# Self attention of a perceiver block: projections of the normalised rows as three products of high and low parts, another order of work on four engines, six buffers single instead of double

## The chip, the cores and the metric

One core of one Trainium2 chip. The metric is the device time of one execution in microseconds (us), median of several runs. The engines are named as the profile names them: PE (TensorE, the matrix engine), DVE (VectorE), ACT (ScalarE), POOL (GpSimd) and SP (SyncE, which here only issues DMAs).

## The reference

128 sequences of 32 rows of 256 values go through three sub-layers, each added to its input. What matters here is the second one, a self attention with eight heads over the 32 rows of a sequence:

```python
x = x + _L0_xattn_ref(_layernorm(x), ctx_1024, ctx_1024, w_q, w_kv, w_concat)
a = _layernorm(x)
Q = einsum('bsh,nhd->bnsd', a, Wq) + bq      # K and V likewise
qq = einsum('bnsd,ndq->bnsq', Q, Wc2q) + bc2q   # kq likewise from K
fid = einsum('bnsq,bntq->bnst', qq, kq) / maximum(|qq| * |kq|, 1e-8)
qw = fid * (1.0 + 0.1 * sin(fid * pi))
cw = einsum('bnsd,bntd->bnst', Q, K) / sqrt(32)
attn = softmax(0.5 * qw + 0.5 * cw) @ V @ Wo + bo
x1 = _layernorm(a + attn) * g1 + beta1       # then a small feed forward on x1
x = x + ...
x = x + _L0_ffn_ref(x, ...)                  # 16 experts and a shared one
```

## The kernel before

The program runs five phases one after the other, with a barrier between them: the cross attention (`phase_attend`), the self attention (`phase_blocks`), two short ones, and the experts. Only `phase_blocks` is touched. It takes the 4096 rows in 16 **blocks** of 256 rows (`N2 = 16`, two halves `j` of 128 rows). Each engine runs its own hand-written loop `for i in range(N2 + LAST)`; in loop `i` it does the early steps for block `i` and later steps for blocks `i-1` to `i-4`. Semaphores order the engines, and buffers are rings indexed by `i % 2`. The order inside each loop is the order of the calls in the code, and an engine that waits holds back all that stands behind it.

The path of a block through the engines, with the names used below:

- SP: `load(i)` fetches the block's input rows `x_c`, `store(i)` writes `x1_b` to memory. SP's loop is `store(i)`, then `load(i + 2)`, so the load of a block stands behind the store of the block two before it.
- PE `turn_an` and `attend` (the last product of the cross attention, lines 739 and 748); DVE `residual` (L1072) adds `x_c` and gives `x1`; DVE `statistics` (L1078, L1082) gives its mean and variance.
- POOL `deviation1` (L682, L684) turns the variance into `rstd`; DVE `normalise` (L1090) gives the normalised rows `a`; PE `turn_a` (L756) transposes them into `turn_ps`, ACT `a_out` (L956) copies them to `a_t`.
- From `a_t` PE makes `to_qubits` (L802), `values` (L778), `keys` (L761) and, one loop later, `queries` (L769). These are float32 products of 128x128 weights with 256 columns, 14 of them for a block, and each one shows as two matmuls in the trace.
- POOL `keep` (L690) makes `a_bo = a + bo`, POOL `residual_shifted` (L702) makes `x1_b = x1 + beta2`, which `store` writes out.
- For block `i-1`: PE `spread_norms` (L830), `dots` (L822), `plain` (L845); DVE `scale`, `fidelity`, `bound`, `finish`, `maxima` and then `lessen`, with ACT's `curve` (sine) between them. For `i-2`: ACT `exp`, DVE `totals`, `probabilities`, `turn_probs`, PE `weigh` (L860). For `i-3`: PE `output` (L872), DVE `residual2`, `statistics2` (L1181, L1185), POOL `deviation2` (L694, L696), then DVE `centre` and `shift` (L1193, L1200). For `i-4`: PE `turn_v1` and `qubits`.

POOL's loop before is `deviation1(i)`, `residual_shifted(i-1)`, `deviation2(i-3)`, `keep(i)`.

## Time and profile before

| | us |
|---|---|
| median of 3 runs | 2055.7 |
| lowest and highest run | 2047.47, 2063.12 |
| the profiled execution, whole | 2053.32 |
| its span in the profile | 2051.5 |

| engine | busy us (share of the span) | instructions |
|---|---|---|
| PE | 1932.0 (94%) | 15672 |
| DVE | 1279.3 (62%) | 3130 |
| ACT | 775.6 (38%) | 1382 |
| POOL | 336.1 (16%) | 617 |

The span falls into the cross attention (to about 425 us), the self attention (425 to 772 us), two short phases (to about 890 us) and the experts (to the end). The page's chain that ended last is PE work of the experts for 56% of the span; it stops there because each phase begins behind a barrier. How long the self attention takes has to be read from that stretch alone. Its 16 blocks show in the trace as a pattern that repeats about every 19 us. Times are from the start of the span.

### The profile page before, as it was taken

How to read it: one execution, taken by the hardware profiler on the slowest of the kernel's cores; microseconds unless marked ns; L12 is line 12 of the kernel's file. 1: busy time of each engine (PE TensorE's matmuls, PEld its weight loads, DVE VectorE, ACT ScalarE, POOL GpSimd, SP SyncE). 2: the span in 40 equal slices, each digit the busy share in tenths (PEclk: the TensorE clock that was granted, in tenths of full speed). 3: DMA queues.
4: the chain of work that ended last, by engine and by line, in shares of the span. 5: the costliest groups of instructions: out<-in, count | busy, mean ns of one | idle time of the engine just before them, and what ended most of it. 6: DMA issues, size and time to landing. Idle time of an engine off the chain costs nothing.

```text
span 2051.5 us, 40761 instructions
## 1 busy us (share of the span) xinstructions
PE 1932.0 (94%) x15672; PEld 1503.8 (73%) x15672; DVE 1279.3 (62%) x3130; ACT 775.6 (38%) x1382; POOL 336.1 (16%) x617
## 2 busy tenths in 40 slices
PE   4899989889999986889999999999999999999998
PEld 2444444357777764568888888888888888888887
DVE  4877877726877867965555555555555555555554
ACT  2666666625555533432222222222222222222222
POOL 4555555211222213410000000000000000000000
PEclk9999999978999985579999999999999999999999
DMA  5554554110110102100000000000000000000002
GB/s 174 157 153 145 156 164 141 30 55 23 33 33 23 33 13 77 37 16 17 16 16 1 16 16 16 1 17 16 16 1 16 16 16 1 16 16 1 1 11 73
DMA packets 68367, 91.33 MB, mean 45 GB/s; under 512 B 10448, under 2 KB 44368, under 8 KB 67920
## 3 DMA queue, kind: packets, MB, share of 16 engines
q1 hardware_dynamic: 46672, 50.85, 8.4%
q10 hardware_dynamic: 21504, 37.88, 5.7%
q8 instruction: 126, 2.06, 0.4%
q14 instruction: 65, 0.53, 0.1%
HBM read 73.59 MB, written 14.73 MB: 43 GB/s over the span
## 4 chain that ended last, share of the span: by engine, by line
PE 56%; issue 0%; DVE 0%; DVEq 0%
PE y_ps L1672 19%; PE gate_ps L1657 19%; PE up_ps L1657 19%; DVE q_all L1739 0%; DVEq L1630 0%
## 5 line engine op out<-in xcount | busy, mean ns | idle before, releaser
L1697 ACT ACTIVATE silu<-gate_ps 128x512 f32<-128x512 f32 x272 | 162.4, 597 | 843.9 <-PE gate_ps L1657 843.9
L1723 DVE TENSOR_TENSOR h<-up_ps,silu 128x512 f32<-128x512 f32 x272 | 188.0, 691 | 452.2 <-PE up_ps L1657 452.2
L1672 PE MATMUL y_ps<-w_hi,h_hi 128*128 128x256 f32 x1088 | 307.6, 283 | 1.6 <-issue 1.6
L1672 PE MATMUL y_ps<-w_lo,h_hi 128*128 128x256 f32 x1088 | 307.4, 283 | 0.0
L1672 PE MATMUL y_ps<-w_hi,h_lo 128*128 128x256 f32 x1088 | 307.4, 282 | 0.0
L1739 DVE SCALAR_TENSOR_TENSOR q_all<-y_ps,comb_all,q_all 128x256 f32<-128x256 f32 x544 | 237.8, 478 | 73.1 <-PE y_ps L1672 72.2
L490 DVE TENSOR_REDUCE top<-s_ps 128x1 f32<-128x257 f32 x512 | 196.6, 414 | 74.9 <-PE s_ps L240 73.8
L1672 PEld LDWEIGHTS y_ps<-w_hi,h_hi 128*128 128x128 f32 x1088 | 207.7, 191 | 7.7 <-issue 1.8
L1672 PEld LDWEIGHTS y_ps<-w_lo,h_hi 128*128 128x128 f32 x1088 | 207.4, 191 | 6.7
L1672 PEld LDWEIGHTS y_ps<-w_hi,h_lo 128*128 128x128 f32 x1088 | 208.1, 191 | 0.0
L359 ACT ACTIVATE probs<-t_ps 128x512 f32<-128x512 f32 x256 | 153.7, 604 | 83.2 <-PE t_ps L249 78.0
L1730 DVE TENSOR_TENSOR h_lo<-h,h_hi 128x512 fp32r<-128x512 f32 x272 | 185.1, 681 | 0.0
L1657 PE MATMUL gate_ps<-c_hi,w_hi 128*128 128x512 f32 x544 | 170.4, 394 | 3.2 <-PEq L54 3.2
L1657 PE MATMUL gate_ps<-c_hi,w_lo 128*128 128x512 f32 x544 | 172.0, 398 | 0.0
L1657 PE MATMUL gate_ps<-c_lo,w_hi 128*128 128x512 f32 x544 | 171.7, 397 | 0.0
L1657 PE MATMUL up_ps<-c_lo,w_hi 128*128 128x512 f32 x544 | 171.5, 397 | 0.0
L1657 PE MATMUL up_ps<-c_hi,w_lo 128*128 128x512 f32 x544 | 171.0, 396 | 0.0
L1657 PE MATMUL up_ps<-c_hi,w_hi 128*128 128x512 f32 x544 | 169.4, 392 | 0.0
L1691 ACT CAST h_hi<-h 128x512 fp32r<-128x512 f32 x272 | 166.2, 611 | 1.0 <-DVE h L1723 1.0
L240 PEld LDWEIGHTS s_ps<-k_stack,q_stack 128*128 128x128 bf16 x512 | 41.7, 98 | 117.4 <-DVE top L490 85.0
L240 PE MATMUL s_ps<-k_stack,q_stack 128*128 128x257 bf16 x512 | 111.9, 280 | 14.8 <-DVE top L490 9.2
L1657 PEld LDWEIGHTS gate_ps<-c_lo,w_hi 128*128 128x128 f32 x544 | 103.1, 189 | 24.6
(224 smaller groups left out, 3065.0 us busy)
## 6 DMA issues: line engine op xcount, KB each, us to landing
ctx_sb<-in_ctx_t ACTq DMA_DIRECT2D x32, 1028.0 KB, 6.6
raw<-in_experts SPq DMA_DIRECT2D x17, 768.0 KB, 4.2
parts_scratch<-kv_parts SPq DMA_DIRECT2D x96, 64.5 KB
k_stack<-parts_scratch SPq DMA_DIRECT2D x64, 96.8 KB
x_sb<-in_x ACTq DMA_DIRECT2D x32, 128.0 KB, 2.8
x_c<-in_x SPq DMA_DIRECT2D x16, 256.0 KB, 2.9
x_scratch<-x_b SPq DMA_DIRECT2D x16, 256.0 KB, 2.2
x_f<-x_scratch SPq DMA_DIRECT2D x16, 256.0 KB, 2.6
```

Of the source, the lines that this page charges most:

```text
L240: nc.tensor.matmul(s_ps[:, n % SB, 0:KEYS], q_stack[:, g % QR, b, 4 * blk:4 * blk + 4, :].rearrange("p h t -> p (h t)"), k_stack[:, g % KR ...
L359: nc.scalar.activation(probs[:, g % 2, b, c, :], t_ps[:, n % 2, :], ACT.Exp).then_inc(s["exp_out"], 1)
L490: nc.vector.tensor_reduce(top[:, b, blk:blk + 1], s_ps[:, n % SB, 0:KEYS], AX, ALU.max).then_inc(s["top_out"], 1)
L1657: mm = nc.tensor.matmul(ps[u % 2][:], wp[:, e % 2, which, k, inner], t[cp][:, k, span], start=(i == 0), stop=(i == len(terms) - 1))
L1672: mm = nc.tensor.matmul(y_ps[j % 2][:, c, :], hp[:, 2 * (j % 2) + half, P * c:P * (c + 1)], wp[:, e % 2, 2, half, :], start=(i == 0), stop ...
L1691: nc.scalar.copy(h_hi[:, u % 4], h[:, u % 2]).then_inc(s["hi_out"], 1)
L1697: nc.scalar.activation(silu[:, u % 2], gate_ps[u % 2][:], ACT.Silu).then_inc(s["silu_out"], 1)
L1723: nc.vector.tensor_tensor(h[:, u % 2], up_ps[u % 2][:], silu[:, u % 2], ALU.mult).then_inc(s["h_out"], 1)
L1730: nc.vector.tensor_tensor(h_lo[:, u % 4], h[:, u % 2], h_hi[:, u % 4].bitcast(F32), ALU.subtract).then_inc(s["lo_out"], 1)
L1739: nc.vector.scalar_tensor_tensor(t["y_all"][:, g, :], y_ps[j % 2][:, c, :], t["comb_all"][:, g, e:e + 1], t["y_all"][:, g, :], ALU.mult, A ...
```

## The change

Three things are done at once, all in `phase_blocks`.

1. **High and low parts.** `a_t` is replaced by `a_hi` (the values rounded to float32r, a form that a matmul takes in one pass) and `a_lo` (the rest). ACT writes `a_hi`; DVE has a new step `a_low` that subtracts it from `turn_ps`. The weights are split the same way once, in loop 0 (`parts_out` on ACT, `parts_rest` on DVE, `bits_out` on DVE). Each of the 14 products becomes three, high by high, low by high and high by low, 42 matmuls for a block.
2. **Orders.** The calls in the loops of PE, ACT, DVE and POOL stand in another order. SP's loop is as it was.
3. **Single buffers.** `scaled`, `fid`, `logit`, `probs_c`, `u` and `un` lose their second copy; six waits for the reader of the block before are added.

```diff
                 def keys(i, m):
-                    for k in range(KT):
-                        mm = nc.tensor.matmul(x1_k_ps[:, D * m:D * (m + 1)], loads["wk_self"][:, k, P * m:P * (m + 1)], a_t[:, i % 2, k, :],
-                                              start=(k == 0), stop=(k == KT - 1))
+                    high, low = parts["wk_self"]
+                    terms = [(wp, ap, k) for wp, ap in ((high, a_hi), (low, a_hi), (high, a_lo)) for k in range(KT)]
+                    for z, (wp, ap, k) in enumerate(terms):
+                        mm = nc.tensor.matmul(x1_k_ps[:, D * m:D * (m + 1)], wp[:, k, P * m:P * (m + 1)], ap[:, i % 2, k, :],
+                                              start=(z == 0), stop=(z == len(terms) - 1))
                     mm.then_inc(s["k_sum"], 1)
...
+                def parts_out():
+                    for n, (high, low) in parts.items():
+                        nc.scalar.copy(high[:], loads[n][:]).then_inc(s["parts_hi_out"], 1)
...
+                def parts_rest():
+                    for z, (n, (high, low)) in enumerate(parts.items()):
+                        dve.wait_ge(s["parts_hi_out"], z + 1)
+                        nc.vector.tensor_tensor(low[:], loads[n][:], high[:].bitcast(F32), ALU.subtract).then_inc(s["parts_lo_out"], 1)
+
+                def a_low(i):
+                    dve.wait_ge(s["a_hi_out"], i + 1)
+                    if i >= 2:
+                        dve.wait_ge(s["q_sum"], 2 * (i - 1))
+                    nc.vector.tensor_tensor(a_lo[:, i % 2].rearrange("p k n -> p (k n)"), turn_ps[:], a_hi[:, i % 2].bitcast(F32).rearrange("p k n -> p (k n)"),
+                                            ALU.subtract).then_inc(s["a_lo_out"], 1)
...
                 for i in range(N2 + LAST):
+                    if in_range(i - 2):
+                        residual_shifted(i - 2)
                     if in_range(i):
                         deviation1(i)
-                    if in_range(i - 1):
-                        residual_shifted(i - 1)
                     if in_range(i - 3):
                         deviation2(i - 3)
                     if in_range(i):
```

POOL in the middle of the phase, before; one loop is six rows, here from `deviation1` on (`x1_b` is `residual_shifted`, `a_bo` is `keep`).

```order
L682 TENSOR_TENSOR var_eps_c<-mean_var_c,eps 128x2 [waits aggr_c]
L684 TENSOR_TENSOR rstd_c<-var_eps_c,half 128x2 [waits eps_added_c]
L702 TENSOR_TENSOR x1_b<-x1,beta2_f 128x512 [waits x1_stored0,x1_out_c]
L694 TENSOR_TENSOR var_eps_e<-mean_var_e,eps 128x2 [waits aggr2_c]
L696 TENSOR_TENSOR rstd_e<-var_eps_e,half 128x2 [waits eps_added2_c]
L690 TENSOR_TENSOR a_bo<-a,bo_c 128x512 [waits u_out_c,a_out_c]
```

And the same loop of the changed kernel.

```order
L685 TENSOR_TENSOR var_eps_c<-mean_var_c,eps 128x2 [waits aggr_c]
L687 TENSOR_TENSOR rstd_c<-var_eps_c,half 128x2 [waits eps_added_c]
L697 TENSOR_TENSOR var_eps_e<-mean_var_e,eps 128x2 [waits aggr2_c]
L699 TENSOR_TENSOR rstd_e<-var_eps_e,half 128x2 [waits eps_added2_c]
L693 TENSOR_TENSOR a_bo<-a,bo_c 128x512 [waits u_out_c,a_out_c]
L705 TENSOR_TENSOR x1_b<-x1,beta2_f 128x512 [waits x1_stored1,x1_out_c]
```

`x1_b` of block `i` stood in loop `i+1`, behind `deviation1(i+1)`; it now stands at the head of loop `i+2`, behind `deviation2(i-2)` and `keep(i+1)`.

DVE before, from the step `totals` to `norms_out` of one loop (`u` is `residual2`, `stats_e` and `mean_var_e` are `statistics2`, `ck_blocks` is `spread_keys`).

```order
L1155 TENSOR_REDUCE total<-weight 128x16 [waits weight_out_c]
L1132 TENSOR_SCALAR bounded<-fid 128x512 [waits sine_out_c,fid_out_c]
L1175 TENSOR_TENSOR u<-u_qm_ps,a_bo 128x512 [waits a_bo_out_c,u_sum_c]
L1159 RECIPROCAL inverse<-total 128x16 [waits total_out_c]
L1162 TENSOR_TENSOR probs_c<-weight,inverse 128x512 [waits inverse_out_c]
L1169 STREAM_TRANSPOSE probs_t<-probs_c 128x512 [waits att_sum_c,probs_out_c]
L1181 BN_STATS stats_e<-u 128x6 [waits u_out_c]
L1181 BN_STATS stats_e<-u 128x6
L1183 MEMSET pause_cv 128x1 [waits stat2_c]
L1185 BN_AGGR mean_var_e<-stats_e 128x2 x2
L1098 TENSOR_TENSOR ck_blocks<-cq,mask_c_c 64x1024 [waits dots_sum_c,cq_out_c]
L1205 TENSOR_TENSOR qm_all<-u_qm_ps,b_m 128x16 [waits qm_sum_c]
```

DVE of the changed kernel, from `turn_probs` to the second step of the next loop.

```order
L1212 STREAM_TRANSPOSE probs_t<-probs_c 128x512 [waits att_sum_c,probs_out_c]
L1174 SCALAR_TENSOR_TENSOR sine<-sine,fid 128x512 [waits sine_out_c]
L1180 SCALAR_TENSOR_TENSOR logit<-sine,plain_ps 128x512 [waits top_out_c,less_out_c,plain_sum_c,curved_out_c]
L1185 TENSOR_REDUCE top_c<-logit 128x16 [waits logit_out_c]
L1226 BN_STATS stats_e<-u 128x6 [waits u_out_c]
L1226 BN_STATS stats_e<-u 128x6
L1228 MEMSET pause_cv 128x1 [waits stat2_c]
L1230 BN_AGGR mean_var_e<-stats_e 128x2 x2
L1136 TENSOR_SCALAR n<-n_ps 128x32 [waits n2_sum_c]
L1250 TENSOR_TENSOR qm_all<-u_qm_ps,b_m 128x16 [waits qm_sum_c]
L1131 TENSOR_TENSOR ck_blocks<-cq,mask_c_c 64x1024 [waits dots_sum_c,cq_out_c]
L1191 TENSOR_TENSOR less<-logit,top_c 128x512 [waits weight_out_c,top_out_c]
```

`statistics2` moved behind `finish` and `maxima` (sine, logit, top), and `spread_keys` moved to the end of the loop, where `lessen` of the next loop follows it.

SP of the changed kernel, where the rows are the same as before but for their line numbers.

```order
L664 DMA x1_scratch<-x1_b 128x2x256 [waits x1_b_out_c]
L660 DMA x_c<-in_x 128x2x256 [waits x1_out_c]
L664 DMA x1_scratch<-x1_b 128x2x256 [waits x1_b_out_c]
L660 DMA x_c<-in_x 128x2x256 [waits x1_out_c]
L664 DMA x1_scratch<-x1_b 128x2x256 [waits x1_b_out_c]
```

Each load stands behind a store, which waits for an `x1_b`; nothing moved in this queue.

## Rows read from the trace of the kernel before

**Rows 1.** Windows of the phase: start:end length, then busy us per engine, PEclk, DMA.
```profile
425.28:493.40 68.12, 64.47 (x681) 54.13 (x682) 27.24 (x60) 25.75 (x44) 9.08 (x11) 0.72 0.15 50
493.40:719.43 226.03, 220.26 (x4285) 173.79 (x4284) 181.75 (x407) 126.59 (x215) 61.89 (x72) 1.00 0.10 31
719.43:772.13 52.70, 45.47 (x852) 33.70 (x850) 34.78 (x84) 17.86 (x29) 10.13 (x13) 0.82 0.04 12
535.54:554.47 18.93, 18.45 (x360) 14.58 (x359) 15.17 (x35) 10.60 (x18) 5.12 (x6) 1.00 0.11 30
```

**Rows 2.** Timeline of PE, one period: start us, us, line, out<-in, count [idle before].
```profile
536.80 1.13 PE L802 MATMUL c_dots_ps<-a_t,w_bits 128*128 128x256 f32 x4
...
539.50 0.51 PE L810 MATMUL n_ps<-mask,squares 128*128 128x16 f32 x4
...
540.75 1.97 PE L761 MATMUL x_k_ps<-a_t,wk_self_c 128*128 128x256 f32 x8
542.66 1.00 PE L860 MATMUL att_r_v_ps<-probs_t,v 32*32 32x32 f32 x64
...
545.12 1.99 PE L769 MATMUL vt_q_ps<-a_t,wq_self_c 128*128 128x256 f32 x8
546.95 1.89 PE L748 MATMUL x_k_ps<-w_concat_c,an_t 128*128 128x256 f32 x8
548.67 1.02 PE L830 MATMUL att_r_v_ps<-spread,same_c 128*128 128x512 f32 x2
...
553.78 0.66 PE L756 MATMUL turn_ps<-ident,a 128*128 128x128 f32 x4
```

**Rows 3.** Timeline of PE in the experts: first of 12 matmuls, and what follows.
```profile
1499.73 0.28 PE L1672 MATMUL y_ps<-w_hi,h_hi 128*128 128x256 f32 x1
...
1501.17 0.63 PE L1657 MATMUL gate_ps<-c_hi,w_hi 128*128 128x512 f32 x2
```

**Rows 4.** Timeline of DVE in the self attention, several places.
```profile
436.06 0.73 DVE L1090 TENSOR_SCALAR a<-x,mean_var_c,rstd_c 128x256 f32<-128x256 f32 x2
...
537.54 0.71 DVE L1181 BATCH_NORM_STATS2 stats_e<-u 128x6 f32<-128x256 f32 x2
...
539.33 1.22 DVE L1098 TENSOR_TENSOR ck_blocks<-cq,mask_c_c 64x1024 f32<-64x1024 f32 x1 [0.80 <-ACT cq L984]
...
543.85 0.63 DVE L1150 TENSOR_TENSOR less<-logit,top_c 128x512 f32<-128x512 f32 x1
...
548.87 0.69 DVE L1072 TENSOR_TENSOR x<-x_k_ps,x_c 128x512 f32<-128x512 f32 x1 [2.22 <-PE x_k_ps L748]
...
550.55 0.66 DVE L1119 TENSOR_TENSOR scaled<-att_r_v_ps,inv 128x512 f32<-128x512 f32 x1
551.25 0.69 DVE L1125 SCALAR_TENSOR_TENSOR fid<-scaled,c_dots_ps 128x512 f32<-128x512 f32 x1
551.85 1.54 DVE L1090 TENSOR_SCALAR a<-x,mean_var_c,rstd_c 128x256 f32<-128x256 f32 x2
```

**Rows 5.** Timeline of ACT: the copy of the turned rows in the same period.
```profile
554.47 0.58 ACT L956 COPY a_t<-turn_ps 128x512 f32<-128x512 f32 x1 [5.70 <-PE turn_ps L756]
```

**Rows 6.** Timeline of POOL in the self attention, four operations of three periods.
```profile
502.08 1.23 POOL L694 TENSOR_TENSOR var_eps_e<-mean_var_e,eps 128x2 f32<-128x2 f32 x1 [4.63 <-DVE mean_var_e L1185]
...
538.61 0.20 POOL L694 TENSOR_TENSOR var_eps_e<-mean_var_e,eps 128x2 f32<-128x2 f32 x1 [4.63 <-DVE mean_var_e L1185]
...
539.55 2.13 POOL L690 TENSOR_TENSOR a_bo<-a,bo_c 128x512 f32<-128x512 f32 x1
...
551.65 1.26 POOL L702 TENSOR_TENSOR x_b<-x,beta_f 128x512 f32<-128x512 f32 x1
```

**Rows 7.** Timeline of SP's DMA queue, one pair, and the load's summary.
```profile
552.95 0.37 SPq L661 DMA_DIRECT2D x_scratch<-x_b  x1
553.36 0.47 SPq L657 DMA_DIRECT2D x_c<-in_x  x1
...
x_c<-in_x SPq DMA_DIRECT2D x16, 256.0 KB, 2.9
```

More of the change, by code:

```diff
@@ L590, in phase_blocks @@
         a_bo = sb("a_bo", [P, 4, 2, D])
-        a_t = sb("a_t", [P, 2, KT, 2 * P])
+        a_hi = sb("a_hi", [P, 2, KT, 2 * P], F32R)
+        a_lo = sb("a_lo", [P, 2, KT, 2 * P], F32R)
+        parts = {n: (sb(n + "_hi", [P, KT, D], F32R), sb(n + "_lo", [P, KT, D], F32R)) for n in ("wq_self", "wk_self", "wv_self")}
         qk = sb("qk", [P, 2, KT, 2, 2 * P])
         v = sb("v", [P, 3, 2, D])
-        w_bits = sb("w_bits", [P, KT, P])
+        bits_hi = sb("bits_hi", [P, KT, P], F32R)
+        bits_lo = sb("bits_lo", [P, KT, P], F32R)
         b_bits = sb("b_bits", [P, 1])
@@ L767, in queries @@
                         pe.wait_ge(s["v_t_out"], i - 3)
-                    for k in range(KT):
-                        mm = nc.tensor.matmul(vt_q_ps[:, D * m:D * (m + 1)], loads["wq_self"][:, k, P * m:P * (m + 1)], a_t[:, i % 2, k, :],
-                                              start=(k == 0), stop=(k == KT - 1))
+                    high, low = parts["wq_self"]
+                    terms = [(wp, ap, k) for wp, ap in ((high, a_hi), (low, a_hi), (high, a_lo)) for k in range(KT)]
+                    for z, (wp, ap, k) in enumerate(terms):
+                        mm = nc.tensor.matmul(vt_q_ps[:, D * m:D * (m + 1)], wp[:, k, P * m:P * (m + 1)], ap[:, i % 2, k, :],
+                                              start=(z == 0), stop=(z == len(terms) - 1))
                     mm.then_inc(s["q_sum"], 1)
@@ L775, in values @@
                         pe.wait_ge(s["scaled_out"], i)
+                    high, low = parts["wv_self"]
+                    terms = [(wp, ap, k) for wp, ap in ((high, a_hi), (low, a_hi), (high, a_lo)) for k in range(KT)]
                     for j in range(2):
-                        for k in range(KT):
-                            mm = nc.tensor.matmul(att_r_v_ps[:, D * j:D * (j + 1)], a_t[:, i % 2, k, P * j:P * (j + 1)], loads["wv_self"][:, k, :],
-                                                  start=(k == 0), stop=(k == KT - 1))
+                        for z, (wp, ap, k) in enumerate(terms):
+                            mm = nc.tensor.matmul(att_r_v_ps[:, D * j:D * (j + 1)], ap[:, i % 2, k, P * j:P * (j + 1)], wp[:, k, :],
+                                                  start=(z == 0), stop=(z == len(terms) - 1))
                     mm.then_inc(s["v_sum"], 1)
@@ L799, in to_qubits @@
                     else:
-                        pe.wait_ge(s["bits_out"], 3)
-                    for k in range(KT):
-                        mm = nc.tensor.matmul(c_dots_ps[:, 0:2 * P], w_bits[:, k, :], a_t[:, i % 2, k, :], start=(k == 0), stop=(k == KT - 1))
+                        pe.wait_ge(s["bits_out"], 4)
+                        pe.wait_ge(s["parts_lo_out"], 3)
+                    terms = [(wp, ap, k) for wp, ap in ((bits_hi, a_hi), (bits_lo, a_hi), (bits_hi, a_lo)) for k in range(KT)]
+                    for z, (wp, ap, k) in enumerate(terms):
+                        mm = nc.tensor.matmul(c_dots_ps[:, 0:2 * P], wp[:, k, :], ap[:, i % 2, k, :], start=(z == 0), stop=(z == len(terms) - 1))
                     mm.then_inc(s["c_sum"], 1)
@@ L896, in _ @@
                         turn_an(i)
+                    if in_range(i - 1):
+                        queries(i - 1, 0)
+                        queries(i - 1, 1)
                     if in_range(i - 3):
@@ L937, in _ @@
                     if in_range(i):
+                        norms(i)
                         keys(i, 0)
@@ L1225, in _ @@
                         scale(i - 1)
-                        fidelity(i - 1)
+                    if in_range(i - 2):
+                        totals(i - 2)
                     if in_range(i):
@@ L1230, in _ @@
                         fold_out()
+                    if in_range(i - 1):
+                        fidelity(i - 1)
+                        bound(i - 1)
+                    if in_range(i):
+                        a_low(i)
                     if in_range(i - 2):
-                        totals(i - 2)
-                    if in_range(i - 1):
-                        bound(i - 1)
+                        probabilities(i - 2)
                     if in_range(i - 3):
@@ L1237, in _ @@
                     if in_range(i - 2):
-                        probabilities(i - 2)
                         turn_probs(i - 2)
+                    if in_range(i - 1):
+                        finish(i - 1)
+                        maxima(i - 1)
                     if in_range(i - 3):
@@ L1242, in _ @@
                     if in_range(i):
-                        spread_keys(i)
+                        norms_out(i)
+                    if i == N2 + 1:
+                        fold_back_out()
                     if in_range(i - 4):
@@ L1246, in _ @@
                     if in_range(i):
-                        norms_out(i)
-                    if in_range(i - 1):
-                        finish(i - 1)
-                        maxima(i - 1)
-                    if i == N2 + 1:
-                        fold_back_out()
+                        spread_keys(i)
 def flat(ap):
```

116 lines of the change are left out of this document (65 added, 51 removed).

## The prediction

> **What bounds the kernel now.** I read the phase's windows first. In the middle stretch of the self attention, from `residual` of block 3 (493.40) to that of block 15 (719.43), PE works for 220.3 of 226.0 us at a granted clock of 1.00, DVE for 182, ACT for 127, POOL for 62 [rows 1]. That is 12 periods of 18.84 us on the mean, 18.93 in most of them. PE's timeline of one period then shows no idle time ahead of any of its operations [rows 2]: PE is the bound, and nothing else waits long for anything but PE (DVE's `residual` stands idle 2.22 us for `attend` [rows 4], ACT's copy 5.70 us for the transposes [rows 5]). The first stretch (68 us, clock 0.72) holds the start and loops 0 to 2, the last one (53 us) the drain [rows 1]. The phases before and after are not touched, and each starts behind a barrier, so what this stretch gains or loses moves the end by the same amount.
>
> **What PE saves.** Before, for a block: `to_qubits` and `values` last from 536.80 to 539.50, 2.70 us; `keys` 540.75 to 542.66, 1.91; `queries` 545.12 to 546.95, 1.83 [rows 2]. Together 6.44 us for 14 products. After, there are 42 matmuls of 128x128 with 256 columns in float32r. The experts run that very form: 12 of them from 1499.73 to 1501.17, 0.12 us each [rows 3], so 42 take 5.04. PE saves 1.40 us a block, and its own work in a period falls from 18.93 to 17.5. If PE stayed the bound, 12 periods would take 210 us, 16 less than now.
>
> **What DVE and ACT get.** `a_low` is a 128x512 subtraction with one operand in PSUM, as `residual` is: 0.69 [rows 4]. ACT's cast stands for its copy, 0.58 [rows 5]. DVE had 18.93 - 15.17 = 3.8 us free in a period [rows 1], so as mere busy time this fits. The casts and subtractions of the weights in loop 0 (three each, about 0.6 and 0.7) lie in the time in which DVE waits for the first `attend`; I cost them at nothing (uncovered: 3 us, once). `bits_lo` adds about 0.45 to the first `normalise`. The six waits of the single buffers are for readers that stand earlier in the same loop of DVE, or that PE or ACT finished half a period ago: nothing.
>
> **What POOL's new order does.** SP's loop is unchanged: the load for block i+2 stands behind the store of block i, which waits for `x1_b` of block i. Before, POOL made `x1_b` of a block right behind the `deviation1` of the next (551.65), and the load went out at 553.36 [rows 6, 7], some 14 us ahead of the `residual` that needs it. Now `x1_b` of block i stands at the head of loop i+2, behind `keep(i+1)`, which stands behind `deviation2(i-2)`; and this waits for `statistics2`, which DVE now does late in its loop, behind `finish` and `maxima`. So the load of block i+2 is issued in the very loop whose `residual(i+2)` reads it. That closes a ring with exactly one turn a period: residual, DVE's loop, `statistics2`, POOL, store, load, next residual. Its length is a lower bound of the period.
>
> Its length, counted from the start of `residual`. DVE reaches `scale` at 1.68 (548.87 to 550.55). Operations of this size start 0.60 apart, or 0.70 if one needs the last (551.85 - 551.25, 551.25 - 550.55) [rows 4]. After `scale` and `totals`, `normalise` starts at 2.88 and takes 0.73 (as at 436.06; the 1.54 at 551.85 lay beside POOL's `x1_b`, which is gone from there) [rows 4, 6]: 3.61. `turn_a` to the ACT copy takes 0.69 (553.78 to 554.47), the cast 0.58 [rows 2, 5], two hand-overs 0.1: `a_low` starts at about 4.98; `fidelity` and `bound` fit in between. Then `a_low`, `inverse` (about 0.3), `probs`, `residual2`, `turn_probs`, two dependent steps of `finish` and `maxima`: 5 x 0.60 + 0.3 + 2 x 0.70 = 4.7, so `statistics2` starts at 9.68. From there to `deviation2` on POOL 1.07 (537.54 to 538.61), from it to `keep` 0.94 (to 539.55) [rows 4, 6]: 11.69. `keep` and `x1_b` are the same form, 1.26 undisturbed [rows 6]: 14.2. From the end of `x1_b` (552.91) to the issue of the load 0.45, landing 2.9 us later [rows 7]: **17.6 us**, if nothing disturbs POOL. That is already a little over PE's 17.5.
>
> It will be disturbed. POOL's `keep` took 2.13 instead of 1.26 where DVE's `spread_keys` (two SBUF inputs) ran beside it, and `deviation2`'s small first step 1.23 instead of 0.20 where it started just behind one [rows 4, 6]. In the new order `spread_keys` stands right behind `statistics2`, and `lessen`, `spread_out`, `centre` and `shift` follow it without a break. If POOL's `deviation2` gets in first, only `keep` waits, 0.87: the ring is 18.5. If `spread_keys` is first, `deviation2` waits 1.03 and `x1_b` waits once behind an operation like `lessen`, 0.63 [rows 4]: 19.3. I take the middle, 18.9; 12 periods make 226.8 against 226.0, +0.8. The gain of PE goes into waiting at `turn_a`.
>
> The GPSIMD Engine Reference of the Trainium skill (section "Key points") says that GpSimd shares its SBUF interfaces with VectorE and contends with instructions of two SBUF inputs. The trace agrees, with the 2.13 above; by the page alone every one of the five DVE steps named could hold POOL, which is the third rival. DMA: Bandwidth & Descriptors of the Trainium skill (section "Anatomy of one DMA") puts a transfer at about 2.0 us plus bytes over 436 GB/s, an estimate of 2.6 us for these 256 KB; by it the ring would be 0.3 shorter and the whole 3.6 us faster. The row has 2.9 and the sum goes by it.
>
> **Start and drain.** The ring does not bind yet in the first three loops, since `deviation2` begins in loop 3. There PE saves three times 1.40 us, more where its clock is low (0.72 [rows 1]), say 5.2; 0.45 (`bits_lo`) and 0.7 (`a_low` of block 0, which nothing hides) come off: -4. At the other end, `turn_a` of block 15 no longer waits for PE: it starts 3.7 us behind `residual` instead of 4.91 (548.87 to 553.78) [rows 2, 4], and the products of block 15 save 1.4: -2.6, say -3.
>
> **Sum.** +0.8 - 4 - 3 = -6 us. The profiled execution took 2053.3 us (span 2051.5), 2.4 under the median of 2055.7; from the median the sum gives about 2050.
>
> **The rivals.**
> - *PE stays the bound.* The ring needs only be 0.1 shorter than the undisturbed sum, and some of its steps might overlap better. For it: DVE's order lets several operations start under 0.6 apart, and the landing can be faster. Against: it needs POOL undisturbed, which the rows speak against. 12 x 17.5 - 226.0 - 7 = -23: 2033 us. Chance 0.2.
> - *POOL waits every time* behind a DVE step: `deviation2` 1.03, `keep` and `x1_b` 0.63 each, 17.6 + 2.3 = 19.9: 12 x 19.9 - 226.0 - 7 = +6: 2062 us. Chance 0.18.
> - *Slower: the clock of TensorE falls.* With the ring, PE stands idle at `turn_a` for about 1.4 us in each period, among small matmuls. In the first stretch, where PE had idle stretches and small matmuls, the granted clock was 0.72 on the mean, between the levels of 1.2 and 2.4 GHz [rows 1]. PE has 1.4 us of slack at a ring of 18.9; at half clock for 3 us it is used up, and from there PE decides again. With a clock of 0.8 in the middle, PE's 17.5 become 21.9: 12 x 21.9 - 226.0 - 7 = +30: 2086 us. Against: the middle stretch held 1.00 throughout [rows 1]. Chance 0.1.
> - *Forecast*, the ring at 18.3 to 19.5: 2042 to 2057 us, chance 0.52.
>
> **Numbers.** 2050 us; the range takes in the first two rivals, and at its upper end 5 us more for a period or two at the low clock: 2033 to 2067. This kernel's measurement can tell about 1% (20.6 us) from no change. Faster by more needs all of PE's gain and a little more: half of the first rival, 0.11. Slower by more needs the clock: 0.09. The rest, 0.80, is within 1%, both signs in it.
>
> **What would show it.** Right: in the middle, periods of 18.5 to 19.3; `residual` waits for the DMA `x_c` and not for `attend`; PE idles 1 to 2 us before `turn_a`; the load is issued some 3 us ahead of the residual; 42 matmuls take 5.0 us. Wrong: periods of 17.5 without idle time on PE (the ring was over-counted), `keep` and `x1_b` at 1.26 each, or float32r products 0.12 us apart not reached because the weights change with each one.

## The result, and the profile after

| | before | changed |
|---|---|---|
| median of 20 runs each | 2056.18 us | 2063.84 us |
| lowest and highest | 2047.47, 2064.18 | 2056.36, 2080.35 |
| profiled execution, whole | 2053.32 | 2070.99 |
| its span | 2051.5 | 2069.2 |

The changed kernel is slower by a ratio of 1.004 (95% interval 1.0021 to 1.006). The forecast was 2050 us, 6 us faster; the time lies inside the range of 2033 to 2067, but on the other side of the kernel before, by 7.7 us. The difference is within 1% (20.6 us), to which the prediction gave a chance of 0.80, and clear of the noise.

The first line of the page, busy time of each engine (share of the span), answers to the table of before. PE has 174 matmul records more and 4 us less to do.

```profile
PE 1927.9 (93%) x15846; PEld 1515.7 (73%) x15896; DVE 1300.9 (63%) x3150; ACT 782.0 (38%) x1385; POOL 341.9 (17%) x617
```

The windows answer to [rows 1]: start:end length, then busy us of PE, PE's weight loads, DVE, ACT and POOL, the granted clock, the DMA share and GB/s. The first row ends at `residual` of block 3, the second at that of block 15, and the third is one quiet period in the middle.

```profile
431.80:493.14 61.34, 55.45 (x726) 48.33 (x730) 31.45 (x68) 26.57 (x46) 9.32 (x11) 0.78 0.18 56
493.14:729.19 236.05, 221.54 (x4519) 183.55 (x4518) 198.38 (x420) 131.33 (x217) 67.77 (x72) 0.95 0.10 29
570.20:589.34 19.14, 18.85 (x409) 15.04 (x410) 16.56 (x36) 11.22 (x19) 5.69 (x6) 1.00 0.11 30
```

Counted on the same marks (first `turn_an`, `residual` 3, `residual` 15, first step of the next phase), the phase went like this. The changed kernel was profiled twice, the second time as one of the experiments below.

| | start | middle | drain | phase |
|---|---|---|---|---|
| before | 68.08 | 226.03 | 53.41 | 347.5 |
| forecast, change | -4 | +0.8 | -3 | -6 |
| changed, first profile | 61.30 | 236.05 | 60.96 | 358.3 |
| changed, second profile | 63.51 | 236.14 | 53.90 | 353.6 |

So the middle is 10 us longer, the start is shorter by 5 to 7, and the drain is longer by 0.5 or by 7.5. That is +6.0 us in the second profile, near the difference of the medians, and +10.8 in the first. A further 6.5 us by which the first profile differs from before lies ahead of the phase, in code that was not touched (its start lay between 423 and 436 us over all kernels of this study).

The ring can be read off one period. DVE's timeline from `a_low` to the next `residual` (start us, us, engine, line, operation; in brackets the idle time ahead of it and what ended it):

```profile
575.16 0.69 DVE L1123 TENSOR_TENSOR a_lo<-turn_ps,a_hi 128x512 fp32r<-128x512 f32 x1 [0.31 <-ACT a_hi L968]
...
579.88 0.74 DVE L1226 BATCH_NORM_STATS2 stats_e<-u 128x6 f32<-128x256 f32 x2
...
581.10 1.22 DVE L1131 TENSOR_TENSOR ck_blocks<-cq,mask_c_c 64x1024 f32<-64x1024 f32 x1
582.35 0.69 DVE L1191 TENSOR_TENSOR less<-logit,top_c 128x512 f32<-128x512 f32 x1
...
583.34 1.40 DVE L1147 TENSOR_TENSOR spread<-inv,ident_s_c 128x512 f32<-128x512 f32 x1
584.66 1.89 DVE L1238 SCALAR_TENSOR_TENSOR un<-u,mean_var_e,g_c 128x256 f32<-128x256 f32 x2
586.65 0.88 DVE L1245 SCALAR_TENSOR_TENSOR q_all<-un,rstd_e,beta_c 128x256 f32<-128x256 f32 x2
589.34 0.69 DVE L1093 TENSOR_TENSOR x<-x_k_ps,x_c 128x512 f32<-128x512 f32 x1 [1.81 <-issue]
```

POOL's timeline of the same period, where [rows 6] had `x_b` long before these:

```profile
580.99 0.20 POOL L697 TENSOR_TENSOR var_eps_e<-mean_var_e,eps 128x2 f32<-128x2 f32 x1 [7.97 <-DVE mean_var_e L1230]
581.26 1.61 POOL L699 TENSOR_TENSOR rstd_e<-var_eps_e,half 128x2 f32<-128x2 f32 x1
582.84 1.34 POOL L693 TENSOR_TENSOR a_bo<-a,bo_c 128x512 f32<-128x512 f32 x1
584.14 1.72 POOL L705 TENSOR_TENSOR x_b<-x,beta_f 128x512 f32<-128x512 f32 x1
```

SP's queue, the store and the load behind it (against [rows 7]):

```profile
585.89 0.37 SPq L664 DMA_DIRECT2D x_scratch<-x_b  x1
586.30 0.47 SPq L660 DMA_DIRECT2D x_c<-in_x  x1
```

The load of this block is issued at 586.30 and its `residual` starts at 589.34, 3.04 us later and 1.81 us after DVE was ready. The view names no engine for that wait ("issue"), and `attend` had ended (it started at 585.34 and took 2.00). What it waits for is the load, whose landing in this period is 3.0 us. Before, the same load was issued some 14 us ahead.

The view of the tile `x_c` lists what ended the idle time ahead of `residual`, and how the landings spread. After:

```profile
its engine sat idle before it (us, times) until:
  issue: 17.6, 8
  PE x_k_ps L752: 14.1, 8
...
DMA to landing us min/median/max: 2.7/3.1/4.6
```

The same view of before, in which all 16 waits were for `attend`:

```profile
  PE x_k_ps L748: 41.4, 16
...
DMA to landing us min/median/max: 2.6/2.9/5.1
```

After, the view puts 8 of the 16 waits down to `attend`, and that is too many: `residual` waits for `attend` and for the load, and the view names one. The rows of block 7, load, `attend` and `residual`, show it:

```profile
567.05 0.66 SPq L660 DMA_DIRECT2D x_c<-in_x  x1
```

```profile
567.56 2.00 PE L752 MATMUL x_k_ps<-w_concat_c,an_t 128*128 128x256 f32 x8
```

```profile
570.20 0.69 DVE L1093 TENSOR_TENSOR x<-x_k_ps,x_c 128x512 f32<-128x512 f32 x1 [1.26 <-PE x_k_ps L752]
```

`attend` ended at 569.56, and the load landed 3.1 us behind its issue, at 570.15. Read block by block like this, 11 of the 12 `residual` of the middle start 0.03 to 0.12 us behind the landing of their load, with `attend` ended 0.5 us or more before. Only that of block 14 waited for `attend`.

The spread of the landings was there before. Of the 12 loads of the middle then, read one by one, four landed in 4.2, 4.3, 4.3 and 5.1 us, and their mean was 3.43 against a median of 3.0 (2.9 over all 16). Nobody waited for them.

PE's timeline of the changed kernel has the products in their new form (each row two matmuls), and what follows them:

```profile
576.34 0.50 PE L814 MATMUL c_dots_ps<-a_hi,bits_hi 128*128 128x256 f32 x2
...
578.59 0.95 PE L902 MATMUL u_qm_ps<-w_m,v_t 128*128 128x8 f32 x8
...
579.85 0.48 PE L767 MATMUL x_k_ps<-a_hi,wk_self_hi 128*128 128x256 f32 x2
580.17 0.40 PE L767 MATMUL x_k_ps<-a_hi,wk_self_lo 128*128 128x256 f32 x2
580.40 0.40 PE L767 MATMUL x_k_ps<-a_lo,wk_self_hi 128*128 128x256 f32 x2
...
581.45 1.01 PE L872 MATMUL att_r_v_ps<-probs_t,v 32*32 32x32 f32 x64
```

`to_qubits` and `values` last from 576.34 to 578.59 (2.25 us), `keys` from 579.85 to 581.45 (1.60), and `queries` the same 1.60: 5.45 us a block instead of 6.44.

PE waits at `turn_a`, but not in every period. Three `turn_a` in a row, of blocks 6, 7 and 8, with the first product behind that of block 6:

```profile
554.69 0.66 PE L760 MATMUL turn_ps<-ident,a 128*128 128x128 f32 x4 [1.22 <-DVE a L1111]
...
557.38 0.80 PE L814 MATMUL c_dots_ps<-a_hi,bits_hi 128*128 128x256 f32 x2
...
573.84 0.66 PE L760 MATMUL turn_ps<-ident,a 128*128 128x128 f32 x4
...
592.98 0.66 PE L760 MATMUL turn_ps<-ident,a 128*128 128x128 f32 x4 [1.24 <-DVE a L1111]
```

The window behind the wait of block 6 has a granted clock of 0.50, the lower of the two levels (1.2 GHz):

```profile
557.38:560.10 2.72, 2.72 (x18) 2.72 (x13) 2.68 (x5) 1.57 (x4) 0.00 (x0) 0.50 0.00 0
```

PE works off the same matmuls 1.37 us later there than in the period behind it (`keys` starts 7.38 us behind `turn_a` at 562.07, against 6.01 at 579.85). That is about as long as it would have waited next, so `turn_a` of block 7 has no wait. Of the seven waits at `turn_a` in the middle (1.08 to 2.52 us), six had such a fall in the rest of their period, which shows as a clock of 0.91 or 0.92 for that period (0.83 once); behind the seventh, at 592.98, the clock stayed at 1.00, as it did in all five periods without a wait. While the load is what `residual` waits for, the fall costs nothing: the period from 551.04 to 570.20 has a clock of 0.91 and is 19.16 us long.

### The profile page after: what moved, and what is told of

Read it like the earlier page. It is cut to its first block, busy times and chain, and to the rows that moved or that the text cites. A ratio compares the mean times of both kernels' runs of the same rounds, so it can differ in the third digit from the quotient of the medians.

```text
span 2069.2 us, 41272 instructions
## 1 busy us (share of the span) xinstructions
PE 1927.9 (93%) x15846; PEld 1515.7 (73%) x15896; DVE 1300.9 (63%) x3150; ACT 782.0 (38%) x1385; POOL 341.9 (17%) x617
## 4 chain that ended last, share of the span: by engine, by line
PE 56%; issue 0%; DVE 0%; DVEq 0%
PE y_ps L1719 19%; PE gate_ps L1704 18%; PE up_ps L1704 18%; DVE q_all L1786 0%; DVEq L1677 0%
## 5 line engine op out<-in xcount | busy, mean ns | idle before, releaser
L240 PE MATMUL s_ps<-k_stack,q_stack 128*128 128x257 bf16 x512 | 112.3, 281 | 17.3 <-DVE top L490 9.6
```

What stands on the lines that cost most here:

```text
L240: nc.tensor.matmul(s_ps[:, n % SB, 0:KEYS], q_stack[:, g % QR, b, 4 * blk:4 * blk + 4, :].rearrange("p h t -> p (h t)"), k_stack[:, g % KR ...
```

## Experiments

Every kernel was measured together with the kernel before, and the ratio is to that. Start, middle and drain are read from its profile at the marks of the table above. "Period" is the distance of two `residual` in the middle.

**1. The load ahead of the store.** In SP's loop of the changed kernel, two calls are swapped.

```diff
                 for i in range(N2):
-                    store(i)
                     if in_range(i + 2):
                         load(i + 2)
+                    store(i)
```

> The changed kernel, with only SP's loop altered: load(i + 2) is issued ahead of store(i), so it no longer waits for x1_b. Theory A (the ring residual, statistics2, POOL, store, load, residual sets the period): the ring loses its DMA part (0.45 + 3 us), falls to about 16 us and PE decides; middle periods 17.5 to 17.7 instead of 19.15 to 20.8, residual waits for attend, granted clock of the middle 1.00; time about 2064 - 25 (middle) - 7 (drain, whose low clock began in such a wait) = 2032 us, plus or minus 6. Theory B (the longer path turn_a, a_hi, a_lo, to_qubits is what holds PE, and the late load only coincides): no change, 2064 plus or minus 4. Theory C (the float32r products load the array less and the clock falls for that, wait or no wait): the middle keeps a clock of 0.95, about 2055.

Measured: 2034.23 us (4 runs) against 2059.28, ratio 0.9872 (0.9839 to 0.9905). Start, middle, drain: 63.4, 211.7, 51.0; ten periods of 17.68 in a row. The window of one period; the `residual` at its end has no idle time ahead of it:

```profile
577.89:595.57 17.68, 17.39 (x380) 14.53 (x376) 16.48 (x37) 10.94 (x19) 5.69 (x6) 1.00 0.11 32
```

The same `residual` on DVE's timeline:

```profile
595.57 0.68 DVE L1093 TENSOR_TENSOR x<-x_k_ps,x_c 128x512 f32<-128x512 f32 x1
```

It follows that all 24 us of the middle between this kernel and the changed one hang on one edge, the load behind the store. POOL and DVE get in each other's way here as before (`spread` 1.40, `un` 1.88), and it costs nothing. PE is the bound again. The clock stands at 1.00 in all twelve periods. This version is 1.3% faster than the kernel before and faster than the changed one; it has the lowest median of the study, though the interval of experiment 2 overlaps its own.

**2. `statistics2` early again.** The other end of the ring, on DVE.

```diff
+                    if in_range(i - 3):
+                        statistics2(i - 3)
                     if in_range(i - 1):
                         finish(i - 1)
                         maxima(i - 1)
-                    if in_range(i - 3):
-                        statistics2(i - 3)
```

> The changed kernel with DVE's statistics2 back ahead of finish and maxima, the load still behind the store. Theory A: the ring is shorter by finish and maxima, 2.0 us, 19.15 - 2.0 = 17.1 us, under PE's 17.5: middle periods about 17.6, clock near 1.00, time about 2035 us (2030 to 2042). Theory B: no change, 2064. If the contention of POOL with spread_keys grows because both now start elsewhere, the ring is 17.1 to 18.5 and the time up to 2050.

Measured: 2036.81 us (4 runs) against 2059.28, ratio 0.988 (0.9842 to 0.9918); middle 218.7. Eight periods are between 17.3 and 17.9, the others 18.3 to 21.6 (the longest at a clock of 0.76, with `residual` waiting for `attend`). Here the ring is about as long as PE's own period, so a load that lands on time costs nothing and a late one does. The `residual` of this period of 19.01 us waited for a load of 4.9, as the DMA view of the same period says (issues, KB, us to landing):

```profile
595.21 0.69 DVE L1093 TENSOR_TENSOR x<-x_k_ps,x_c 128x512 f32<-128x512 f32 x1 [2.13 <-issue]
```

```profile
x_c<-in_x SPq DMA_DIRECT2D x1, 256.0 KB, 4.9
```

**3. POOL's old order in the changed kernel.**

```diff
                 for i in range(N2 + LAST):
-                    if in_range(i - 2):
-                        residual_shifted(i - 2)
                     if in_range(i):
                         deviation1(i)
+                    if in_range(i - 1):
+                        residual_shifted(i - 1)
```

> The changed kernel with POOL's loop in the order of before (x1_b right behind deviation1, a loop earlier). Theory A: the load goes out about 3.3 us behind residual, some 11 us ahead of its use; the ring is gone, PE decides: periods 17.7 to 17.9 (normalise is held by x1_b again, 1.54 instead of 0.73 us, which may cost PE 0.1), time about 2035 us (2030 to 2040). If POOL's order only shifts the wait to another place: 2050 or more.

Measured: 2042.53 us (5 runs) against 2055.53, ratio 0.9929 (0.9898 to 0.996); middle 216.2, eleven periods of 18.09 to 18.11. The loads stand 13.6 us ahead of their `residual` again. One of them landed as late as 4.8 us, and the period in which it did is 18.11 like the others: the same lateness that cost 1.3 us in experiment 2 costs nothing here. The period is 0.4 us longer than in experiment 1, and the time above the 2030 to 2040 expected: `normalise`, beside `x1_b` again, takes 1.67 us instead of 0.74, and PE waits 0.2 us at `turn_a` in each period. The timeline of DVE at the end of that period, and the DMA view of the load in it:

```profile
648.25 0.69 DVE L1093 TENSOR_TENSOR x<-x_k_ps,x_c 128x512 f32<-128x512 f32 x1 [0.83 <-PE x_k_ps L752]
```

```profile
x_c<-in_x SPq DMA_DIRECT2D x1, 256.0 KB, 4.8
```

**4. POOL's new order in the kernel before**, the same edit the other way round.

```diff
                 for i in range(N2 + LAST):
+                    if in_range(i - 2):
+                        residual_shifted(i - 2)
                     if in_range(i):
                         deviation1(i)
-                    if in_range(i - 1):
-                        residual_shifted(i - 1)
```

> The kernel before with only POOL's loop in the new order (x1_b at the head of the loop, one loop later). Theory A (a ring, whose length is a sum): with DVE's old order statistics2 starts 7.6 us behind residual instead of 9.7 to 9.9 and there is no a_low, so the ring is 7.6 + 1.07 + 0.94 + 2.13 + 1.26 + 0.45 + 2.9 = 16.4 us, below PE's 18.93: no change, 2056 plus or minus 4, though the load is now issued only some 3 us ahead of the residual that reads it. Theory D (POOL's new order is bad by itself): slower by 5 us or more.

Measured: 2057.19 us (10 runs) against 2059.28, ratio 0.9987 (0.9968 to 1.0006); middle 226.3, periods 18.93. The load is now issued 6.22 us ahead of its `residual`, more than the 3 us I had thought, and `residual` waits for `attend` as before:

```profile
588.77 0.69 DVE L1072 TENSOR_TENSOR x<-x_k_ps,x_c 128x512 f32<-128x512 f32 x1 [1.68 <-PE x_k_ps L748]
```

So POOL's order alone is harmless; with before's place of `statistics2` the ring is 3.2 us shorter than PE's period. Experiment 2 shows that the ring also needs the late `statistics2`. Whether the two orders together would close it without the products was not tested (the 19.14 us of the changed ring, with `a_low` in it, is more than 18.93).

**5. Two more reductions in the ring**, in the changed kernel and in that of experiment 1, between `maxima` and `statistics2`.

```diff
                         maxima(i - 1)
+                        for z in range(2):
+                            nc.vector.tensor_reduce(pad[:, z], logit[:], AX, ALU.max)
                     if in_range(i - 3):
                         statistics2(i - 3)
```

> The changed kernel with two more DVE reductions of 128x512 (0.69 us each, starts 0.60 apart) between maxima and statistics2, results unused. Theory A (statistics2 lies on the ring): every middle period longer by 1.2 to 1.4 us, 20.3 to 20.5; 12 of them, about +15: 2079 us. If DVE is not on the path: 2064.

> The same two reductions in the kernel whose load is issued ahead of the store. Theory A: no ring through the load there; DVE had about 1 us free in a period of 17.68 (it never waited before residual, though, so little of it may be left): the same two operations cost 0 to 0.5 us a period, 2034 to 2040 us. If they cost 1.2 us a period here too, DVE itself is the bound of that kernel (2049) and the pair says nothing of the ring.

Measured: in the changed kernel 2080.61 us (4 runs) against 2056.16, ratio 1.0134 (1.0094 to 1.0174); with the load ahead 2046.54 (10 runs), ratio 0.9968 (0.9952 to 0.9984). One quiet period of each, the changed kernel first:

```profile
575.61:596.27 20.66, 20.37 (x441) 16.44 (x440) 17.73 (x38) 10.74 (x18) 5.67 (x6) 1.00 0.10 28
```

```profile
580.75:599.16 18.41, 17.60 (x373) 14.44 (x372) 17.64 (x39) 10.75 (x18) 5.67 (x6) 1.00 0.10 31
```

The added pair on DVE's timeline of the second kernel:

```profile
590.42 1.27 DVE L1293 TENSOR_REDUCE pad<-logit 128x16 f32<-128x512 f32 x2
```

The pair occupies DVE for 1.27 us. In the ring the quiet period grows by 1.5 (19.15 to 20.66, a little over the 20.3 to 20.5 expected) though DVE stands free for three of its 20.66 us. With the load ahead it grows by 0.73 (17.68 to 18.41), and there for another reason: DVE is busy for 17.64 of 18.41 us and has no idle time ahead of `residual`, while `attend` ended 1.3 us before it and the load landed some 17 us before. So DVE's own work has become the bound. The experiment shows that DVE's place in the ring counts in full, but the second kernel is not the untouched control that it was meant to be, and its 2046.5 us lie between the two figures expected.

**6. The products and the single buffers with before's orders** on PE, ACT, DVE and POOL (`a_low` put behind `bound`, the splitting of the weights in loop 0).

```diff
 # DVE's loop of the kernel before, with
+                    if i == 0:
+                        parts_rest()
...
                         bound(i - 1)
+                    if in_range(i):
+                        a_low(i)
```

> The products in high and low parts and the single buffers of the change, with the four loops in the order of the kernel before (a_low behind bound, the splits of the weights in loop 0 at the same places as in the change). Theory A (only the new orders close the ring; the products save PE about 1 us a block): load early, middle periods 17.7 to 18.2 (to_qubits now needs turn_a, a_hi and a_low, about 2.1 us, and PE has 1.95 us of other work there, so a stall of 0.1 to 0.3), time 2034 to 2044 us. Theory E (the products themselves slow DVE and PE and no order helps): 2056 or more.

Measured: 2048.29 us (10 runs) against 2055.53, ratio 0.9972 (0.9951 to 0.9994); middle 224.6. Seven periods are of 17.97 or 17.98 us, 0.95 less than before. Three of 20.4 to 20.6 stand between them, at a granted clock of 0.92, with idle times of PE of 0.6 to 0.8 us that the view puts down to nothing. Together they are 7.4 us over the others, more than the 4.3 us by which the time lies above the 2034 to 2044 expected. Why they come is open. So the products are a gain by themselves, of 0.95 us a block where nothing disturbs. The other new orders are worth something too, since experiments 1 and 3 are faster still. The late load costs more than both bring.

**7. Only the six single buffers**, in the kernel before, with the changed kernel's waits (seven new ones and one altered, where the description of the change counts six).

```diff
-        scaled = sb("scaled", [P, 2, HS, S])
+        scaled = sb("scaled", [P, HS, S])
...
+                    if i:
+                        dve.wait_ge(s["fid_out"], i)
```

> The kernel before with the six buffers single and the waits that this needs, nothing else. All the added waits are for readers that are done by then: no change, 2056 us plus or minus 4 and periods of 18.93. If one of them bites (fidelity waiting for finish of the block before would be the first), DVE's order stalls and it is 5 us or more slower.

Measured: 2055.57 us (10 runs) against 2055.53, ratio 0.9999 (0.998 to 1.0019); periods 18.93, one of 20.81 at a clock of 0.92. The single buffers cost nothing.

**8. The changed kernel once more**, unchanged, as a second profile and a second median.

> The changed kernel once more, for a second profile. What every execution must show by theory A: load to residual 2.9 to 3.1 us in most periods, those periods 19.1 to 19.2 long, and every longer period longer by what its load took longer (a landing of 4 us gives a period of 20). What may differ from the first profile: which loads are slow, and whether the drain falls to the lower clock (61 us) or not (53). Time 2064 plus or minus 6; middle 230 to 240 us.

Measured: 2067.90 us (10 runs) against 2056.16, ratio 1.005 (1.002 to 1.008). Quiet periods are 19.04 to 19.15 again, and the middle 236.14. The quiet ones alone would make 12 x 19.1 = 229.2. The rest comes in single periods of 19.4 to 21.6, most of them of two kinds. In one kind (three periods) a load lands in 3.2 to 4.2 us. In the other (21.58 and 19.88, at clocks of 0.76 and 0.83) the load had landed in 2.7 or 2.8, and `residual` waited for `attend`, since PE was late at a low clock. The expectation had only the first kind. The longest, 21.58, began like this on PE (the last of these rows took 0.50 in the quiet period above):

```profile
656.23 0.66 PE L760 MATMUL turn_ps<-ident,a 128*128 128x128 f32 x4 [1.53 <-DVE a L1111]
...
658.92 0.80 PE L814 MATMUL c_dots_ps<-a_hi,bits_hi 128*128 128x256 f32 x2
```

And the window behind it, with the granted clock of 0.57:

```profile
657.00:665.00 8.00, 7.90 (x129) 7.52 (x117) 5.84 (x14) 5.57 (x8) 1.55 (x3) 0.57 0.01 2
```

**9. Filler on PE.** Eight float32r matmuls with a result that nobody reads, ahead of `turn_a`, where PE waits: in all loops from 4 on, in loops 4 to 14, or in loop 15 alone.

```diff
                     if in_range(i - 3):
                         output(i - 3)
+                    if 4 <= i < N2:
+                        for _ in range(FILLERS):
+                            nc.tensor.matmul(n2_ps[:, 256:512], parts["wq_self"][0][:, 0, 0:P], parts["wq_self"][0][:, 1, :], start=True, stop=True)
                     if in_range(i):
                         turn_a(i)
```

> The changed kernel with 8 extra float32r matmuls of 256 columns (0.12 us each, about 1 us a loop) ahead of turn_a in loops 4 to 15, written to PSUM columns that nothing reads. Theory A (PE has idle time there, the ring sets the period at 19.15 us, and all above that comes from clock falls during the wait): the extra work hides in the wait and keeps the clock up; middle periods 19.1 to 19.2 with a clock of 1.00, drain about 53 us instead of 61; time about 2064 - 6 - 7 = 2051 us. If the clock falls have no part in it: 2064, no change. Theory B (PE or its path is the bound): 12 x 0.96 = 11.5 us more, 2075.

> The 8 extra matmuls in loops 4 to 14 and not in 15. Fillers in all loops gave 2057 against a base of 2059, fillers in the last alone 2064 against 2056. If what the fillers give comes from the clock of the middle (fewer periods in which a clock fall adds to the ring or carries into the drain): about as with all, 2052 to 2058. If it was the drain after all: 2064. If the gain of the fillers came by chance of the loads' landings: anywhere between, and the periods show it: the same load-to-residual times as without fillers.

> The changed kernel with the 8 extra matmuls ahead of turn_a only in loop 15, the last one with a turn_a. In the profile of the changed kernel the clock fell there, in a wait of 1.88 us, and stayed at its lower level through the drain (61 us against 53). If that one wait is what costs the drain: middle as in the changed kernel (236), drain about 53, time 2064 - 8 = 2056 us. If the drain is slow for its own small matmuls (its clock falls wherever it begins): no change, 2064. If the low clocks of the middle cost as much as those of the drain, most of what the fillers in all loops gave must be missing here: above 2060.

Measured, 10 runs each:

| filler in loops | median, before beside it | ratio (95%) | start, middle, drain |
|---|---|---|---|
| 4 to 15 | 2056.90, 2059.28 | 0.9988 (0.9967 to 1.0008) | 58.9, 230.9, 52.5 |
| 4 to 14 | 2053.44, 2056.16 | 0.9985 (0.9961 to 1.0009) | 63.5, 230.4, 52.9 |
| 15 | 2064.18, 2055.53 | 1.0034 (1.0009 to 1.0059) | 60.8, 241.0, 52.4 |

More work for PE made the changed kernel faster. The kernel of the second row was measured together with that of experiment 8, and lies 14.5 us below it; the intervals of their ratios do not overlap. The window of a period says what stayed: the ring is as long as ever, and DVE still waits for the load.

```profile
585.71:604.69 18.98, 18.45 (x395) 15.44 (x380) 16.57 (x35) 10.95 (x18) 5.70 (x6) 1.00 0.10 30
```

In both profiles with the filler in the middle, all periods but two or three lie between 18.98 and 19.27, at a clock of 1.00 in all but one of the twelve. From block 6 to the end of the middle PE waits 0.42 us or less at `turn_a` (0.78 once), and the periods at 0.91 are gone. With the filler in the last loop alone there is no gain. The drain is near 53 us in all three rows, but it is so in the second profile of the changed kernel too, without a filler. That profile has a period of 25.83 at a clock of 0.60, behind a wait at `turn_a` of 1.72, with the load landed in 3.1 long before:

```profile
683.19:709.02 25.83, 23.85 (x310) 20.69 (x314) 15.59 (x35) 10.94 (x18) 4.24 (x6) 0.60 0.07 22
```

So part of what the changed kernel loses is a loss of clock in the middle, through PE's own waits. The late landings were also rarer in the two profiles with filler (one of 3.4 in the one, none over 3.1 in the other). Why a filler on PE should have to do with a DMA I can't say, and one profile each doesn't show that it has.

## Why the prediction was wrong by its own steps

The ring was forecast and is there. The sum went wrong in the terms that stand on it. Two steps failed: the landing of the load was taken at its median, twelve times, and the clock of TensorE was put at nothing, in the middle and in the drain. POOL's part of the ring was 0.25 us too short besides. The table adds up the change of the phase, each cell read from the periods of the two profiles.

| | forecast | first profile | second profile |
|---|---|---|---|
| start | -4 | -6.8 | -4.6 |
| middle, 12 quiet periods (18.9; 19.15; 19.1) | +0.8 | +3.8 | +3.2 |
| middle, loads that landed later than the quiet ones | 0 | +4.4 | +2.4 |
| middle, PE late (below) | 0 | +1.9 | +4.5 |
| drain | -3 | +7.5 | +0.5 |
| phase | -6 | +10.8 | +6.0 |

"PE late" is what is left of the middle: periods at whose end `attend` came last (0.76 us in the first profile, 2.5 and 0.8 in the second), and the 0.4 to 0.5 us by which the load goes out later behind a `residual` that waited for `attend` (16.5 to 16.6 us behind it instead of 16.1).

- **The ring: right.** `residual` waits for `x_c`, the load is issued 3.0 us ahead, and any one of three cuts (experiments 1 to 3) brings back periods of 17.3 to 18.1. The quiet period of 19.14 to 19.16 lies in the 18.5 to 19.3 of the forecast. PE idles at `turn_a` as forecast, 1.1 to 1.4 us in quiet periods, but not in each one: behind most waits it loses that much by the clock and has no wait the next time.
- **The ring's DVE part: right within 0.02**: `a_low` starts 4.96 us behind `residual` (forecast 4.98), and `statistics2` 9.68 (579.88 - 570.20). From there to POOL 1.11 (forecast 1.07).
- **POOL's part: too short.** The middle of two cases was taken, 18.9. In the period shown, `deviation2` got in first (0.20), but its second step took 1.61, behind `spread_keys`; then `a_bo` 1.34 and `x1_b` 1.72. From `deviation2` to the end of `x1_b` that is 585.86 - 580.99 = 4.87, where the undisturbed sum had 0.94 + 1.26 + 1.26 = 3.46. With 0.44 and 3.04 behind it the ring is 19.14. The prediction had let `x1_b` run undisturbed in the first case, though `spread_out` and `centre`, named as following without a break, stand beside it. The two engines hold each other: `spread` took 1.40 on DVE and `un` 1.89, against 0.87 for the same step where POOL is free. The GPSIMD Engine Reference of the Trainium skill (section "Key points") lets GpSimd contend with VectorE instructions of two SBUF inputs; the rows agree, and show that both sides pay. The term was short by 0.25 us, 3 us over 12 periods.
- **The landing: a step that failed.** The sum took the median, 2.9, twelve times. A wait for each load costs the mean, and the late ones in full. In the first profile the 12 landings had a mean of 3.33 (4.6, 4.2, 3.8 and 3.6 among them), in the second 3.07. The three periods that the first three of these end are 20.80, 20.42 and 19.97 long, 1.65, 1.27 and 0.82 over the quiet ones. SP's queue and DVE show the dearest one, 4.66 us from issue to `residual`:

```profile
624.71 0.47 SPq L660 DMA_DIRECT2D x_c<-in_x  x1
```

```profile
629.37 0.69 DVE L1093 TENSOR_TENSOR x<-x_k_ps,x_c 128x512 f32<-128x512 f32 x1 [2.77 <-issue]
```

  The spread could have been read before the forecast: with the mean of before's 12 landings, 3.43, instead of 2.9 the sum is 6.4 us more, and the forecast about 2056. DMA: Bandwidth & Descriptors of the Trainium skill (section "Anatomy of one DMA") gives an estimate of 2.6 us for this load, by figures that it states for DMAs issued by GpSimd; this one is issued by SP. No landing of the middle was that short; they took 2.7 to 4.6.
- **The clock: the other step that failed.** It stood in the sum at nothing, and as a rival it was weighed at 0.1, as a fall to 0.8 throughout. The rival's way of thinking was right: "at half clock for 3 us it is used up" is what the rows show, a wait of 1.22, 2.7 us at 0.50, and 1.37 us of slack gone. But it came in stretches, 0.95 over the middle, and cost something only where PE fell behind the load. The deepest stretches stood behind long waits at `turn_a`: 2.07 us at 692.63, 1.53 in the second profile, 1.72 with the filler in loop 15, and 2.23 ahead of a period of 25.82 with the two reductions (clock 0.60). A late landing makes such a wait longer, so the one loss can bring the other. It is no simple rule: the longest wait of the middle, 2.52 at 516.38, left its period at 0.91, and experiments 6 and 7 have periods at 0.92 with no wait for the ring. What the clock costs is not shown by an experiment apart from the landings. The two filler kernels bound both together, at 236.1 - 230.6 = 5.5 us of the middle.
- **The drain: wrong in sign, and by how much is chance of the execution.** PE waited 1.88 us at `turn_a` of block 15, and then ran at half clock for some 23 us:

```profile
732.83 0.66 PE L760 MATMUL turn_ps<-ident,a 128*128 128x128 f32 x4 [1.88 <-DVE a L1111]
```

The window behind it, where the clock stood at 0.50:

```profile
737.00:757.00 20.00, 19.55 (x250) 16.28 (x249) 11.19 (x24) 9.76 (x16) 3.34 (x4) 0.50 0.05 15
```

  In the second profile PE waited 2.00 us at the same place, the clock was back at 1.00 from 748 to 763 us, and the drain is 53.9. So the wait alone does not decide it. With no ring (experiment 1) the drain is 51.0, and 2.4 of the 3 us forecast are there. The prediction weighed the clock for the middle alone.
- **PE's saving: 1.0 us a block, not 1.40.** The matmuls do come 0.12 us apart, but the first pair behind a float32 product takes 0.32 instead of 0.24 (579.85 to 580.17), and each group pays some 0.1 more until the next one starts: 5.45 against 5.04. PE's own period is 17.98 with the old orders (experiment 6) and 17.68 with the new ones (experiment 1), not 17.5. As PE wasn't the bound, this cost nothing here.
- **The start: right in kind, better in size**, -6.8 and -4.6 for -4. The splitting of the weights lies ahead of the first `attend`, as forecast.
- **The single buffers: right**, nothing (experiment 7).
- **The range: held by luck.** 2063.8 lies in it because of the rival with a ring of 19.9 us and the 5 us on top. That ring did not come, the quiet one is 19.15; late landings and the clock brought the mean period to 19.67.

What is left open: why one load in three or four lands half a microsecond to two late (in kernels with and without the ring, mostly between 505 and 730 us), what the idle times of PE in experiment 6 are, when a wait brings a fall of the clock and how long it lasts, and how the loss in the middle would divide if one of its two causes were taken away.

## What to carry to other kernels

When a step moves that gates an entry of a DMA queue, follow the queue behind it: a load that stands behind a store takes on whatever that store waits for, and if this comes late in the loop the load closes a ring through all engines, which no engine's busy time shows. Price a transfer that somebody waits for by its mean and its spread and not by its median, and look for the spread where it is still hidden. A wait that opens on PE is not free slack either: price what the clock may take behind it, to the end of the phase. In a queue that works in order, issue the loads ahead of the stores; here two swapped calls turned a change of +0.4% into one of -1.3%.

## What the hardware showed that was not expected

- A POOL operation of two columns, 0.70 us by itself, took 1.61 beside DVE's `spread_keys`, and DVE's `un` 1.89 instead of 0.87 beside POOL's `x1_b`: a long operation on either engine holds the other for most of a microsecond.
- A 256 KB load landed in anything from 2.6 to 5.1 us in the kernel before, with a median of 2.9 over all 16, at a DMA share of 10%. Each load of the middle goes out 0.41 us behind a store of the same size.
- PE ran the phase faster with a microsecond of useless matmuls in each loop than with a wait in their place (2053.4 against 2067.9 us).
- Behind most waits of PE of 1.1 to 1.4 us, in a kernel whose PE is 94% busy in the middle, the granted clock fell to 0.50 for about 3 us and took back what the wait had left (the window at 557.38). The average of the period hides it: 0.91.
